# A graph layer on one core: routing products moved to VectorE, slots compared in pairs, checks and first one-hots placed earlier

## What was changed

- `vals` is made on VectorE (same expression), no longer on GpSimd.
- `ohr` is laid out `[slot pairs of columns, 128 slots, 2]` instead of `[128 slots, 16]`; `iota_r` shrinks accordingly; a matmul's weights are now every second element, before every sixteenth.
- The product -mean x rstd (`nm`) moves from VectorE to ScalarE as three small operations for a pair of tiles.
- The checks (`good`, `fits`) move into the last steps of the first loop; the copies of the merged context move into the attention loop.
- During attention ScalarE rounds `y_hi` of the windows as they land (5 to a semaphore, 8 before), five groups behind its own work. Of the subtractions `y_lo`, VectorE keeps each fourth window, and GpSimd does the others from the end of the queries on (before: half each, after attention).
- The first six pairs of one-hots of block 0 are made in the last steps of attention. Buffers move for this.

```diff
-WL = 8
+WL = 5
+LEAD = 5
+SHARE = 4
...
-        iota_r = rt("iota_r", [128, 128 * GC], BF16)
+        iota_r = rt("iota_r", [128, 2 * 128], BF16)
...
-        ohr = [rt(f"ohr{k}", [128, 128, GC], BF16) for k in range(2)]
+        ohr = [rt(f"ohr{k}", [128, GC // 2, 128, 2], BF16) for k in range(2)]
...
@@ gpsimd
-            run_mixed(gp, [(AHEAD, NS, of_pair(root1)), (0, NG, values), (AHEAD + 4, NS, add_root), (AHEAD + 4, NS, add_exponents)], AHEAD + 7,
+            run_mixed(gp, [(AHEAD, NS, of_pair(root1)), (AHEAD + 4, NS, add_root), (AHEAD + 4, NS, add_exponents)], AHEAD + 7,
                       {1: low_weights})
...
+            with gp.If(fast == 1):
+                gp.wait_ge(v_qs, G)
+                gp.memset(y_hi[:, :, D:D + 2].bitcast(F32), 1.0).then_inc(p_one, 1)
+                for w in range(NG):
+                    if w % SHARE:
+                        gp.wait_ge(a_hi, w + 1)
+                        gp.tensor_tensor(y_lo[:, w, :], y_raw[:, w, :], y_hi[:, w, 0:D].bitcast(F32), ALU.subtract).then_inc(p_lo, 1)
             gp.wait_ge(v_at, G)
...
@@ scalar
+            def less_mean(s):
+
+                act.wait_ge(v_ag, s + 1)
+                wait(act, a_nm, s - 1)
+                act.activation(less[:], mv[:, :, 0:1].rearrange("p t a -> p (t a)"), ACT.Copy, scale=-1.0).then_inc(a_less, 2)
+
             def norm(s):
 
-                act.wait_ge(v_nm, s + 1)
+                act.wait_ge(v_rs, s + 1)
+                act.wait_ge(a_less, s + 1)
+                wait(act, a_xn, s - 1)
+                for t in range(2):
+                    act.activation(nm[:, t:t + 1], less[:, t:t + 1], ACT.Copy, scale=rs[:, t:t + 1]).then_inc(a_nm, 1)
...
+            with act.If(fast == 1):
+                for g in range(G):
+                    keep_turned(g, g % 2)
+                    if g >= LEAD:
+                        for w in range(2 * (g - LEAD), 2 * (g - LEAD) + 2):
+                            high(w)
...
@@ tensor
                 for c in range(GC):
-                    mm = pe.matmul(ps[:, 7, 0:2 * NI], ohr[par][:, :, c], vals[par][:, :, :, c].rearrange("p k i -> p (k i)"),
+                    mm = pe.matmul(ps[:, 7, 0:2 * NI], ohr[par][:, c // 2, :, c % 2], vals[par][:, :, :, c].rearrange("p k i -> p (k i)"),
                                    start=(c == 0), stop=(c == GC - 1))
...
@@ vector
-                col = rank[:, bass.ds(g * GC, GC)].rearrange("p (a c) -> p a c", a=1).to_broadcast([128, 128, GC])
-                v.tensor_tensor(ohr[par], col, iota_r.rearrange("p (r c) -> p r c", c=GC), ALU.is_equal).then_inc(r_ohr, 1)
+                over_c = [128, GC // 2, 128, 2]
+                col = rank[:, bass.ds(g * GC, GC)].rearrange("p (c a b) -> p c a b", a=1, b=2).to_broadcast(over_c)
+                slots = iota_r.rearrange("p (a r b) -> p a r b", a=1, b=2).to_broadcast(over_c)
+                v.tensor_tensor(ohr[par], col, slots, ALU.is_equal).then_inc(r_ohr, 1)
...
-            run_mixed(v, [(AHEAD + 1, NS, of_pair(less_mean)), (AHEAD, NS, stats1), (1, NG, pick_rank), (AHEAD, NS, stats2),
-                          (AHEAD + 3, NS, xt_low), (0, NG, hot_block), (1, NG, sum_rank), (AHEAD + 4, NS, keys), (0, NG, count_own), (1, NG, hot_rank)],
-                      AHEAD + 7, {NG + 1: windows})
+            run_mixed(v, [(AHEAD, NS, stats1), (1, NG, pick_rank), (AHEAD, NS, stats2),
+                          (AHEAD + 3, NS, xt_low), (0, NG, hot_block), (1, NG, sum_rank), (AHEAD + 4, NS, keys), (0, NG, count_own), (0, NG, values), (1, NG, hot_rank)],
+                      AHEAD + 7, {NG + 1: windows, NG + 2: fit})
...
+            with v.If(fast == 1):
+                run_mixed(v, attention, 8, {0: keep_context, 1: keep_merged, G: first_slots(0), G + 1: first_slots(1), G + 2: first_slots(2)})
...
             with v.If(fast == 1):
-                columns(0)
                 for q in range(QP):
-                    hot_slots(q, q, ring(q))
-                    low(q)
+                    if q >= 6:
+                        hot_slots(q, q, ring(q))
+                    for w in (2 * q, 2 * q + 1):
+                        if w % SHARE == 0:
+                            low(w)
```

More of the change, by code:

```diff
@@ L35 @@
 XB = 8
-WL = 8
+WL = 5
+LEAD = 5
+SHARE = 4
+BEHIND = 2736
 AHEAD = 1
@@ L174, in gps_layer @@
         nm = rt("nm", [NB, 2])
+        less = rt("less", [NB, 2])
         xn = rt("xn", [NB, 2, D])
@@ L223, in gps_layer @@
         phase.close()
+        y_hi = pb("y_hi", [128, NG, D + 2], F32R)
+        cnt_T = [pb(f"cnt_T{k}", [128, 2, 2, 128], F32R) for k in range(2)]
+        phase.close()
+        agg2 = pb("agg2", [NB, NS, D + 1])
+        phase.close()
+        flat = y_raw.rearrange("p g d -> p (g d)")
+        w2_sb = flat[0:H + 1, 0:NE * (D + 1)].rearrange("p (e d) -> p e d", d=D + 1)
+        w1_sb = flat[:, W1_AT * D:W1_AT * D + 2 * NE * H].rearrange("p (c e h) -> p c e h", c=2, h=H)
+        xs = pb("xs", [128, XB, 2, XR])
+        xsn = pb("xsn", [128, 2, 2, D])
+        xsT = pb("xsT", [128, 2, 2, 2, 128])
+        w1_x = pb("w1_x", [128, 8, 2, H])
+        w2_x = pb("w2_x", [H + 1, 8, D + 1])
+        hT = pb("hT", [H + 1, 2, 2, 128])
+        ys = pb("ys", [128, XB, 2, D])
+        phase.close()
+        sb("behind_sums", [128, NG * (D + 2) + 2 * 512])
         fst = sb("fst", [NB, 2, 6])[:]
@@ L252, in gps_layer @@
         slot_u = sb("slot_u", [NB, NS], U32)[:]
[L255 to L265, removed]
+        cm = sb("cm", [NB, 2])[:]
+        cr = sb("cr", [NB, 2])[:]
         src2 = pb("src2", [128, EC], I32)
@@ L275, in gps_layer @@
         phase.close()
[L278 to L287, removed]
+        pb("behind_attention", [128, BEHIND])
+        oht = pb("oht", [128, RING + TAIL, 2, 128], BF16)
+        ohs = pb("ohs", [128, RING + TAIL, 2, 256], BF16)
         phase.close()
@@ L300, in gps_layer @@
             "pe_q", "a_ql", "a_qp", "a_qx", "p_qf", "pe_ks", "v_ks", "v_pr", "v_rd"))
-        v_mx, v_rc, v_qs, pe_qt, a_qt, pe_at, v_at, v_nm, s_in0 = (sem(n) for n in (
-            "v_mx", "v_rc", "v_qs", "pe_qt", "a_qt", "pe_at", "v_at", "v_nm", "s_in0"))
+        v_mx, v_rc, v_qs, pe_qt, a_qt, pe_at, v_at, a_nm, a_less, s_in0 = (sem(n) for n in (
+            "v_mx", "v_rc", "v_qs", "pe_qt", "a_qt", "pe_at", "v_at", "a_nm", "a_less", "s_in0"))
         s_e, p_ix, v_sub, v_oh, pe_e, v_agg = (sem(n) for n in (
@@ L318, in gps_layer @@
             "r_ld", "r_pad", "r_v", "pe_base", "r_fit", "pe_fit"))
-        r_oh, r_pre, pe_rk, r_prod, r_r, r_ohr, p_val, pe_rt, a_rv, r_ready = (sem(n) for n in (
-            "r_oh", "r_pre", "pe_rk", "r_prod", "r_r", "r_ohr", "p_val", "pe_rt", "a_rv", "r_ready"))
+        r_oh, r_pre, pe_rk, r_prod, r_r, r_ohr, v_val, pe_rt, a_rv, r_ready = (sem(n) for n in (
+            "r_oh", "r_pre", "pe_rk", "r_prod", "r_r", "r_ohr", "v_val", "pe_rt", "a_rv", "r_ready"))
         p_lo, a_hi, v_lo, v_o, pe_a, a_cn, pe_d, v_cm, v_cr, v_ev, x1_ready = (sem(n) for n in (
@@ L327, in gps_layer @@
         y_out = [sem(f"y_out{k}") for k in range(2)]
-        w_in = g_in
+        w_in = g_in + [sem(f"w_in{k}") for k in range(-(-NG // WL) - UN)]
         x_v = x.rearrange("(b s) d -> b s d", s=NS)
@@ L415, in _ @@
             gp.memset(restart[:].rearrange("p (i c) -> p i c", c=GC)[:, :, 0:1], 0.0).then_inc(q_c, 1)
-            for t, pattern, base, mult in ((iota_b, [[1, 256]], 1, 0), (iota_r, [[1, 128], [0, GC]], 0, 0),
+            for t, pattern, base, mult in ((iota_b, [[1, 256]], 1, 0), (iota_r, [[1, 128], [0, 2]], 0, 0),
                                            (iota_i, [[1, NI], [0, GC]], -NI, 0), (pcol, [[1, 1]], 1, 1)):
@@ L514, in _ @@
                              pattern=[[1, 128]], channel_multiplier=-1).then_inc(p_k, 1)
-            fast = gp.value_load(fits[0:1, 0:1], min_val=0, max_val=1)
             with gp.If(fast == 1):
[L517 to L521, removed]
                 for g in range(2):
@@ L634, in store_slots @@
                          ps[:, 7, 0:2 * NI].rearrange("p (k i) -> p k i", k=2)).then_inc(a_rv, 1)
+            def less_mean(s):
+                act.wait_ge(v_ag, s + 1)
+                wait(act, a_nm, s - 1)
+                act.activation(less[:], mv[:, :, 0:1].rearrange("p t a -> p (t a)"), ACT.Copy, scale=-1.0).then_inc(a_less, 2)
             def norm(s):
-                act.wait_ge(v_nm, s + 1)
+                act.wait_ge(v_rs, s + 1)
[3 more added lines that the diff above has]
+                    act.activation(nm[:, t:t + 1], less[:, t:t + 1], ACT.Copy, scale=rs[:, t:t + 1]).then_inc(a_nm, 1)
                 wait(act, pe_tr, s - 1)
+                act.wait_ge(a_nm, s + 1)
                 for t in range(2):
@@ L686, in _ @@
             act.wait_ge(s_id, 4)
-            run_mixed(act, [(AHEAD + 1, NS, of_pair(norm)), (2, NG, store_slots), (AHEAD + 3, NS, kv_act), (AHEAD + 2, NS, xt_high)], AHEAD + 7)
```

(108 more changed lines are left out.)

8 lines of the change are left out of this document (removed).

## What the kernel has to compute

```python
xn = layernorm(x)
# graph part: mean over neighbours
agg  = segment_sum(xn[dst], src)          # edge_index = stack([src, dst]); rows are its first entry
mean = agg / max(count, 1)
gnn  = xn @ W1.T + b1 + mean @ W2.T + b2
# linear attention, 8 heads of 32
q, k = elu(xn @ Wq.T) + 1, elu(xn @ Wk.T) + 1;  v = xn @ Wv.T
ctx  = k^T v per head;  D_inv = 1 / max(q . sum(k), 1e-6)
mix  = (q ctx * D_inv) @ Wproj.T + bproj
x    = x + gnn + mix
# mixture of 32 experts, one for each token (argmax of the router)
x    = x + relu(relu(xf @ W1[e] + b1[e]) @ W2[e] + b2[e])     # xf = layernorm(x)
```

## Baseline

| what | value |
|---|---|
| time, median of 3 | 1416.1 us (1414.39 to 1416.87) |
| the profiled execution's own time | 1419.39 us |
| its span | 1417.5 us |
| busy, share of the span: PE, DVE, ACT, POOL | 93%, 82%, 48%, 44% |
| chain that ended last: PE, DVE, issue | 62%, 22%, 10% |
| `vals` on POOL (line 465), 52 times, mean | 2044 ns |
| `ohs` on DVE (line 1226), 1300 times, mean | 299 ns |
| `ohr` weight loads of the routing (line 784), 832 times, mean | 149 ns |
| DVE and PE busy in 100 to 300 us | 200.00 and 198.74 us |

### One profiled run, no edit

How to read it: one execution, slowest core, us unless ns; L and a number is a source line. 1 busy time by engine, 2 the same in 40 slices (tenths; PEclk the granted TensorE clock), 3 DMA queues, 4 the chain that set the end, 5 groups by cost and what they waited for, 6 DMA issues and landing times.

```text
span 1417.5 us, 34553 instructions
## 1 busy us (share of the span) xinstructions
PE 1311.3 (93%) x9990; PEld 1181.3 (83%) x9990; DVE 1160.5 (82%) x4214; ACT 675.4 (48%) x1458; POOL 623.3 (44%) x726
## 2 busy tenths in 40 slices
PE   1899999999798899999999999999999999985994
PEld 0688888888577799999999999999999999974773
DVE  5999999998798978888778888888887778863773
ACT  1455555555125544444444444444444444432772
POOL 5688888887674312222222222222222222223776
PEclk9999999999899999999999999999999999985997
DMA  9300000000237400000000000000000000043651
GB/s 221 53 22 20 19 22 21 19 22 21 76 102 198 125 2 8 10 13 7 7 7 8 7 7 7 7 7 8 11 12 7 7 7 7 8 127 99 191 170 40
DMA packets 61980, 61.44 MB, mean 43 GB/s; under 512 B 22626, under 2 KB 56378, under 8 KB 61749
## 3 DMA queue, kind: packets, MB, share of 16 engines
q1 hardware_dynamic: 41702, 39.47, 11.0%
q0 software_dynamic: 12736, 19.80, 4.6%
q10 hardware_dynamic: 7504, 1.74, 0.6%
HBM read 30.97 MB, written 34.04 MB: 46 GB/s over the span
## 4 chain that ended last, share of the span: by engine, by line
PE 62%; DVE 22%; issue 10%; POOL 2%; DMA 2%; DVEq 1%; ACT 0%; ACTq 0%; POOLq 0%; SPq 0%
PE ps L889 21%; PE ps L890 21%; PE ps L879 9%; DVE ohr L1098 7%; PE ps L1016 3%; PE ps L1025 2%; PE ps L1006 1%; DVE ohs L1226 1%; DVE x_sb L1238 1%; DVE den L1179 1%; PE ps L801 1%; DVE nm L1120 1%; DVE kf L1133 1%; DVE oht L1225 1%; DMA dst_i<-in_dst 1%
## 5 line engine op out<-in xcount | busy, mean ns | idle before, releaser
L889 PE MATMUL ps<-y_hi,cnt_T 128*126 128x258 f32 x2600 | 698.4, 302 | 7.5 <-DVE x_sb L1238 7.5
L890 PE MATMUL ps<-y_lo,cnt_T 128*126 128x256 f32 x2600 | 645.0, 281 | 0.0
L709 ACT CAST cnt_T<-ps 128x512 fp32r<-128x512 f32 x650 | 379.4, 588 | 419.1 <-PE ps L879 416.0
L889 PEld LDWEIGHTS ps<-y_hi,cnt_T 128*126 128x126 f32 x2600 | 488.5, 188 | 17.0 <-DVE x_sb L1238 10.4
L890 PEld LDWEIGHTS ps<-y_lo,cnt_T 128*126 128x126 f32 x2600 | 487.0, 187 | 0.0
L1226 DVE TENSOR_SCALAR ohs<-iota_b,cols 128x256 bf16<-128x256 bf16 x1300 | 388.4, 299 | 0.0
L1225 DVE TENSOR_SCALAR oht<-iota_b,cols 128x128 bf16<-128x128 bf16 x1300 | 336.2, 259 | 7.8 <-PE ps L879 2.0
L879 PE MATMUL ps<-ohs,oht 128*128 128x256 bf16 x1300 | 250.6, 277 | 8.6 <-DVE ohs L1226 7.0
L566 POOL TENSOR_SCALAR fve<-x_sb 125x1 f32<-125x1 f32 x50 | 13.8, 276 | 323.9 <-DVE x_sb L1253 323.9
L465 POOL TENSOR_TENSOR vals<-ohI,vds 128x800 bf16<-128x800 bf16 x52 | 106.3, 2044 | 44.8 <-DVE ohI L1070 38.7
L879 PEld LDWEIGHTS ps<-ohs,oht 128*128 128x128 bf16 x1300 | 79.5, 98 | 39.7 <-DVE ohs L1226 12.9
(11 more groups left out here) (194 smaller groups left out, 2032.9 us busy)
## 6 DMA issues: line engine op xcount, KB each, us to landing
tokens_in<-nobody SPq DMA_DIRECT2D x2, 5200.0 KB, 30.9
xs<-tokens_in SPq DMA_DIRECT2D x40, 260.0 KB, 3.0
y_table<-yz SPq DMA_DIRECT2D x50, 125.0 KB
x_sb<-in_x SPq DMA_DIRECT2D x1, 4928.0 KB
y_raw<-in_w SPq DMA_DIRECT2D x1, 2088.1 KB
y_raw<-in_w SPq DMA_DIRECT2D x1, 2048.0 KB
out<-ys,xs POOLq DMA_INDIRECT x80, 2.4
y_raw<-y_table,window_ix POOLq DMA_INDIRECT x52, 2.7
```

Of the source, the lines that this page charges most:

```text
L709: act.copy(cnt_T[par][:].rearrange("p t h n -> p (t h n)"), ps[:, par, :]).then_inc(a_cn, 1)
L889: pe.matmul(ps[0:NB + 1, 2 + h, 0:D + 2], w, y_hi[:, g, :], start=(first and t == 0), stop=False)
L890: mm = pe.matmul(ps[0:NB + 1, 2 + h, 0:D], w, y_lo[:, g, :], start=False, stop=(last and t == 1))
```

## Forecast, written ahead of the run

The prediction took VectorE and TensorE, both nearly full, to bound the loop, and TensorE the 24 later blocks, unchanged. It summed 1416 - 18 - 6 - 3 = 1389 us, range 1373 to 1406.

## On the chip

Faster: a run takes 0.75% less time than it did.

| | before | after |
|---|---|---|
| time, median of 9 runs each | 1418.64 us | 1408.42 us |
| lowest to highest | 1414.39 to 1420.56 us | 1399.03 to 1411.18 us |
| ratio, 95% interval | | 0.9925 (0.9901 to 0.9949) |
| profiled execution, its time and its span | 1419.39, 1417.5 us | 1407.03, 1405.2 us |

The kernel became 10 us faster in the medians, 12.3 us in the span of the two profiled executions. 1389 us were forecast, and the measured time lies above the range of 1373 to 1406 us.

The account below looks back on a forecast made before the run.

Parts of the forecast that it names:

- Contention between GpSimd and VectorE in the loop: Routing loop: moving products off GpSimd cuts the compare from 2.2 to about 1.5 us; VectorE 5.7 to 5.9 us a step.
- The loop's step: Routing and projection loop: TensorE's 6.1 us limit falls through cheaper weight loads; 5.85 us a step, some 48 steps, -18 us.
- Checks and small products: Preparation of attention: checks moved into the loop free about 2.5 us, reordered small products perhaps 3 more; -6 us.
- The first block: First block of neighbour sums: early one-hots and fewer VectorE subtractions gain, though GpSimd's 39 subtractions can delay one-hots; -3 us.
- The other gains that the -3 us stood for: First block: six pairs of one-hots made early and half of VectorE's subtractions gone should gain.
- The rival by which it would have been slower: Loop: compare at 2.4 us or more, products 0.9, step about 6.9; +31 us, end about 1438; chance of slower 0.08.

Follow-up runs that it names:

- The loop's half of the change alone: Against before: products, pairs layout, mean's product, checks and context copies changed; y splitting and block 0 one-hots stay after attention as before; 1398.24 us, ratio 0.9867.

## Afterwards

### Why the prediction was wrong

**The main cause.** The loop and the preparation of attention brought the kernel forward by 20.9 us (first weighing of queries at 346.02 us instead of 366.93). The stretch from there to the end of the first block of sums then became 7.6 us longer (122.7 us instead of 115.2), because GpSimd's 39 subtractions, 25.6 us without a gap, held up VectorE's one-hots: they started 0.65 or 1.25 us apart instead of 0.16 to 0.20. What was left was 12.3 us of span in the profiled executions, and 10.2 us in the medians: 1418.64 to 1408.42 us. Three runs show it. The loop's half of the change alone took 1398.24 us, and the stretch 117.0 us, so that 1.8 of the 7.6 us were there without the second half; they were not followed up. The whole change with all subtractions on VectorE, which then had 39 more to do, took 1390.96 us, and the stretch 110.7 us, 4.5 less than before. The whole change with the first one-hots made only after attention, but GpSimd's subtractions kept, took 1406.04 us, and the stretch 122.7 us.

**Contention between GpSimd and VectorE in the loop: right.** The forecast read the slot compare's 2.2 us beside GpSimd, against 1.22 us alone, as the two engines holding each other up, and expected about 1.5 us once the products had moved. It was 1.34 us. With the products back on GpSimd (and all subtractions on VectorE) it was 2.20 us again, and the kernel took 0.9895 of the time before instead of 0.9824. The products cost VectorE 0.80 us where 0.5 was estimated, since the products, too, now meet GpSimd's additions: 0.54 us beside none and 1.04 us beside one, in two neighbouring steps. In sum VectorE was busy for 5.9 us a step (193.46 of 200 us), where 5.7 to 5.9 was forecast.

**The loop's step: too low, made up for at its start.** 5.85 us a step and -18 us were forecast (48 steps of 0.35 us less than the stated 6.2 give 17). The steps came 6.06 us apart on average, where they had come 6.29, which is 11 us over the loop, and the loop's last projection came 15.6 us earlier. TensorE became the limit, as the forecast had said (199.89 of 200 us busy), but the pairs layout lowered that limit less than was counted. A weight load fell from 149 to 116 ns; with the old layout and all else changed the projections stood 6.17 us apart instead of 6.06, so the layout gave 0.1 us, where 0.25 had been counted (6.1 to 5.85). What the forecast left out made up for some of it: the first projection started 4.6 us earlier (41.31 instead of 45.91). With the products back on GpSimd it started at 45.21 us, so most of that is the products' too.

The Trainium skill, "SBUF — State Buffer", section "Door 1: The DMA port swizzle (why `[64,N]` ≈ `[32,N]`)", gives memory lines of 16 bytes that want two hits each for full speed. The trace agrees in direction: weights at every sixteenth 2-byte element load in 149 ns, at every second in 116. Adjacent ones load in 98 ns (the one-hots' loads), but these stand before other matmuls, so whether the step of two costs something is not shown.

**Checks and small products: right in sum.** -6 us were forecast, 2.5 for the checks and 3 for the rest. The start of attention gained 5.3 us beyond the loop's 15.6: 1.3 us between the last projection and the copy of the merged context, where the checks had stood, and 4.0 us between that copy and the first weighing.

**The first block: the step that failed.** The forecast said that GpSimd's 39 subtractions run back to back and that "each can hold up a one-hot", and then counted -3 us. It was +7.6 us: the mechanism was named and its sign was wrong, and that is 10.6 of the 14.7 us of span that were missing. Its price could be had from rows that were at hand: a one-hot took 0.67 us beside a subtraction against 0.30 on average, 104 one-hots had to be made, and 39 subtractions of some 0.67 us were to fill 26 us without a gap. If each lets one instruction of VectorE pass, VectorE gets through about 40 in that time. It began 33, of which 24 were one-hots; with all subtractions on VectorE it began 97 in the same 25.6 us. So block 0 starves until GpSimd is done: TensorE waited 13.7 us for VectorE from the end of attention on, against 2.2 with the subtractions on VectorE. Before, GpSimd waited for ScalarE's rounding between two subtractions (mostly 0.76 us), which left VectorE its turns; rounding during attention took these gaps away. The other gains that the -3 us stood for were there: without GpSimd's subtractions the stretch was 4.5 us shorter than before.

The last addition of attention stood behind 24 one-hots in VectorE's order, ten of them beside GpSimd's subtractions, which held TensorE for 9.5 us in one piece. TensorE's granted clock was 0.68, 0.81 and 0.70 in the three stretches of 10 us from 420 us on, where it stays at 1.00 with the subtractions on VectorE. With the one-hots moved behind that addition the same waiting came in smaller pieces (13.9 us in all), and block 0 ended at the same time. How much of the loss is the clock's alone was not separated. TensorE's own busy time, whose ends are modelled, suggests a small part: from 417 us to the end of the block it is 38.0 us, and 35.4 with the subtractions on VectorE, 2.6 of the 12 us by which the block ends later.

**The rival by which it would have been slower: did not come.** It was that the compare, over runs of two elements, loses its fast rate and takes 2.4 us or more. The compare kept its rate: 1.21 us alone, where it took 1.22 with runs of sixteen.

**The sum.** Forecast: 18 + 6 + 3 = 27 us. In the profiled executions: 15.6 + 5.3 - 7.6 = 13.3 us at the end of the first block, and 12.3 at the end of the span.

### What to carry to other kernels

When work is moved off one engine onto another that is seen to hold it up, price it by what it does to the first engine's instructions, not by who has idle time: here GpSimd had the time and VectorE was full, and the kernel was still faster with the subtractions on VectorE (0.9824 of the time before, against 0.9925). Waits between an engine's instructions can be what lets the other engine run; a change that removes them turns a tolerable overlap into a blockade. When a short instruction that another engine waits for is late behind early work in an in-order queue, ask first why the work is slow: here moving 24 one-hots behind such an addition brought the addition forward by 8.2 us and the end of the block by nothing, and where GpSimd made no subtractions the same one-hots ahead of it delayed it by 0.6 us.

### What the runs showed of the hardware that was not expected

- In block 0 the hold-up was one-sided. GpSimd's subtractions ran at 0.66 us each (25.62 us for 39) beside a full VectorE, against 0.68 us for the spaced ones of the kernel before, while VectorE's one-hots took the time of one of them or of two (0.64 and 1.25 us from start to start). In the loop, where VectorE's compare and scan are the longer instructions, GpSimd's additions stretched as well (about 0.73 us alone, 1.43 to 1.72 beside these, in the kernel before).
- The whole change spread over 12 us in nine runs (1399.03 to 1411.18), the same kernel without GpSimd's subtractions over 3.8 us in four, and the one with the first one-hots made after attention, which keeps GpSimd's, over 1.8 us in four. The cause of the spread was not isolated.
- A saving in the loop can be lost in a stalled later stage. With the slot compare laid out as before, attention began 5.1 us later; with the stall in block 0 these had shrunk to 2.6 at the end of block 0 (471.35 against 468.76 us); with the subtractions on VectorE 5.5 us came through whole (462.12 against 456.66). That is one trace each, and whether the kernel's time follows was not settled.
